# Two decoder layers on eight cores: issue order from a table, attention scores in larger pieces, expert sums on TensorE

## The edit

- A table `STEPS` gives the tick of every piece of every stage on every engine, and stages interleave; `ZEROS` gives the number of zero matmuls at each place (`le_sums` is not read by any of them).
- `ml`: scores of the four sequences of a group in one piece; queries are no longer masked per head pair, the matmuls use 32-row tiles instead; gates and scans lie on 4 x 32 partitions; exponential and weighing take one operation per group; two constant loads (`argL`, `argR`) are gone, and GpSimd builds both arguments and the masked keys.
- `at`: scores and values per pair of sequences instead of per half pair; the scaled base of the residual moves from VectorE to ScalarE.
- `le`: VectorE multiplies and accumulates its 12 experts one by one in fused operations, ScalarE weighs its 8, TensorE adds these with the bias in PSUM by matmuls with the identity; GpSimd has no work. `dve.tensor_tensor` adds of folds, bias and result become one add per group.

```diff
+STEPS = {
+    "la": {
+        "pe": {
+            "project": (1, 3, 7, 14),
+            "sums": (4, 9, 16, 21),
+            "final": (10, 18, 26, 32),
+            "norm": (0, 2, 5, 11),
+            "out": (6, 13, 20, 24),
+            "weigh": (8, 15, 22, 29),
+        },
...
+    "ml": {
+        "pe": {
+            "scores": (25, 36, 45, 51),
+            "values": (33, 34, 40, 42, 47, 48, 56, 57),
+            "floor_turn": (28, 37, 43, 49),
+            "gates": (19, 30, 39, 44),
+            "q_turn": (17, 27, 35, 41),
+            "k_turn": (12, 23, 31, 38),
+        },
...
+    "le": {
+        "pe": {
+            "experts": (271, 274, 276, 278, 281, 282, 284, 285, 289, 288, 293, 300, 296, 302, 304, 308, 309, 310, 311, 313),
+            "parts": (280, 295, 303, 312),
+            "bias": (287, 298, 305, 314),
+            "sums": (290, 292, 299, 301, 306, 307, 315, 316),
+        },
+        "act": {
+            "parts": (231, 238, 242, 246),
+            "products": (226, 232, 234, 236, 240, 241, 244, 245),
+        },
+        "dve": {
+            "products": (221, 222, 224, 228, 231, 234, 237, 239, 241, 244, 245, 246),
+            "add": (233, 238, 242, 247),
+        },
+    },
+    "zeros": {
+        "start": (16,),
+        "la_project": (3, 0, 0, 0),
+        "la_sums": (1, 0, 0, 1),
+        "la_final": (0, 0, 0, 0),
+        "la_out": (4, 0, 0, 0),
+        "la_weigh": (0, 0, 0, 0),
+        "ml_scores": (0, 0, 0, 0),
+        "ml_values": (0, 0, 3, 0, 0, 0, 0, 0),
+        "ml_floor": (0, 1, 4, 0),
+        "r0_turn": (5, 4, 8, 0),
+        "r0_logits": (1, 1, 0, 0),
+        "r1_turn": (1, 1, 0, 0),
+        "se_weight": (0, 0, 0, 0),
+        "at_turn": (1, 0, 0, 1, 0, 0, 0, 0, 0, 0, 0, 0, 0, 0, 0, 0, 0, 0, 0, 0, 0, 0, 0, 0, 0, 0, 0, 0, 0, 0, 0, 2),
+        "at_scores": (0, 0, 0, 0, 0, 0, 0, 0),
+        "at_rows": (0, 0, 0, 0, 0, 0, 0, 0),
+        "at_weigh": (0, 0, 0, 0, 0, 0, 0, 0),
+        "le_experts": (0, 0, 0, 0),
+        "le_sums": (3, 11, 9, 1),
+    },
+}
+ZEROS = STEPS["zeros"]
+
+
+def due(ticks, t):
+
+    return [n for n, at in enumerate(ticks) if at == t]
...
-        for r in only(t, ROWS):
-            j, u, b, bank = r // NB, r // NB % 2, r % NB, row_b[r % BANKS]
-            if r == 0:
-                g.idle.work(pe, bank, 8)
-            if b == 0:
-                pe.wait_ge(qG_done, HP * j + HP)
-                pe.wait_ge(kE_done, 2 * j + 2)
-                pe.wait_ge(argL_done, 2 * j + 2)
-                pe.wait_ge(argR_done, HP * j + HP)
-            g.idle.work(pe, bank, IDLE)
-            pe.matmul(s_ps[r % BANKS], kE[:, u, b, :, :], qG[:, u, :, SEQ * b:SEQ * b + SEQ], start=True, stop=True)
-            pe.matmul(e_ps[r % BANKS], argL[:, u, b, :, :], argR[:, u, b, :, :], start=True, stop=False)
-            pe.matmul(e_ps[r % BANKS], g.ident16[:, :], causal[:, :].unsqueeze(1).to_broadcast([P, HP, SEQ]),
-                      start=False, stop=True).then_inc(scores_ready, 1)
-            bank.left = (c_done, r + 1)
-        for r in only(t - VALUES, ROWS):
-            j, u, b, n = r // NB, r // NB % 2, r % NB, r // BPT
-            q = slice(SEQ * (r % BPT), SEQ * (r % BPT) + SEQ)
+        for j in due(on_pe["scores"], t):
+            u = j % 2
+            g.idle.work(pe, row_b[0], ZEROS["ml_scores"][j])
+            pe.wait_ge(kE_done, 2 * j + 2)
+            pe.wait_ge(qT_done, j + 1)
+            for b in range(NB):
+                row_b[b].claim(pe)
+            for b in range(NB):
+                for hp in range(HP):
+                    f = slice(2 * HD * hp, 2 * HD * hp + 2 * HD)
+                    pe.matmul(s_ps[hp][:, SEQ * b:SEQ * b + SEQ], kE[f, u, b, :, :], qT[f, u, SEQ * b:SEQ * b + SEQ],
+                              start=True, stop=True, tile_position=(2 * HD * hp, 0), skip_group_check=True)
+            for b in range(NB):
+                pe.matmul(e_ps[b], g.ident16[:, :], causal[:, :].unsqueeze(1).to_broadcast([P, HP, SEQ]),
+                          start=True, stop=False, skip_group_check=True)
+            pe.wait_ge(argL_done, j + 1)
+            for b in range(NB):
+                r = slice(GW * b, GW * b + GW)
+                pe.matmul(e_ps[b], argL[r, u, :, :], ones_hp[r, :, :], start=False, stop=False,
+                          tile_position=(GW * b, 0), skip_group_check=True)
+            pe.wait_ge(argR_done, j + 1)
+            for b in range(NB):
+                r = slice(GW * b, GW * b + GW)
+                mm = pe.matmul(e_ps[b], ones_h2[r, :, :], argR[r, u, :, :], start=False, stop=True,
+                               tile_position=(GW * b, 0), skip_group_check=True)
+            mm.then_inc(scores_ready, 1)
+            for b in range(NB):
+                row_b[b].left = (c_done, j + 1)
+        for n in due(on_pe["values"], t):
+            j, k = n // TG, n % TG
+            u = j % 2
+            g.idle.work(pe, out_b[k], ZEROS["ml_values"][n])
+            pe.wait_ge(c_done, j + 1)
+            if k == 0:
...
             g.tables.use(act, Tables.EXP_LN)
             act.activation(fl[:, j % 2, :, :], fl_ps, ACT.Exp, scale=-1.0).then_inc(fl_done, 1)
-        for r in only(t - EXP, ROWS):
+        for j in due(on_act["exp"], t):
             g.tables.use(act, Tables.EXP_LN)
-            act.wait_ge(scores_ready, r + 1)
-            if r >= BANKS:
-                act.wait_ge(c_done, r - BANKS + 1)
-            act.activation(dE[:, r % BANKS, :, :], e_ps[r % BANKS], ACT.Exp).then_inc(exps_done, 1)
-        for j in prepared(t, "args"):
+            act.wait_ge(scores_ready, j + 1)
+            if j >= 1:
...
-            dve.wait_ge(exps_done, r + 1)
-            if r >= BANKS:
-                dve.wait_ge(pv_done, r - BANKS + 1)
-            dve.tensor_tensor(cT[:, r % BANKS, :, :], s_ps[r % BANKS], dE[:, r % BANKS, :, :], ALU.mult).then_inc(c_done, 1)
-        for j in only((t - LAST) // NB, N) if (t - LAST) % NB == 0 else ():
+        for j in due(on_dve["weigh"], t):
+            dve.wait_ge(exps_done, j + 1)
+            if j >= 1:
+                dve.wait_ge(pv_done, TG * j)
+            dve.tensor_tensor(cT[:, :, :, :], s_all, dE[:, :, :, :].rearrange("p b h s -> p h b s"), ALU.mult).then_inc(c_done, 1)
+        for j in due(on_dve["last"], t):
...
+        for j in due(on_act["base"], t):
+            if causal(j):
+                act.wait_ge(r_step, 2 * j + 2)
+                act.wait_ge(an_done, TG * j + TG)
+                for k in range(TG):
+                    m = TG * j + k
+                    act.activation(g.x[:, m, :], g.x[:, m, :], ACT.Identity, bias=base[:, 1, k:k + 1],
+                                   scale=base[:, 0, k:k + 1]).then_inc(base_done, 1)
...
-        for k, half in halves(t, 0):
+        for k in due(on_pe["scores"], t):
             j = k // PPG
             u = j % 2
-            if k % PPG == 0 and half == 0:
-                g.idle.work(pe, s_b[0], 3 if j < 3 else 0)
+            if k % PPG == 0:
+                g.idle.work(pe, s_b[0], ZEROS["at_scores"][j])
                 pe.wait_ge(km_done, j + 1)
                 pe.wait_ge(mask_done, M // 2 * (j + 1))
-            for gr in range(GH * half, GH * half + GH):
+            for gr in range(G):
                 s_b[gr].claim(pe)
-                if causal(j):
+            if causal(j):
+                for gr in range(G):
                     pe.matmul(s_b[gr].ap[:, 0:W], g.ident16[:, :], cm[:, :].unsqueeze(1).to_broadcast([P, M, SEQ]),
                               start=True, stop=False, skip_group_check=True)
-            for gr in range(GH * half, GH * half + GH):
+            for gr in range(G):
                 f = slice(M * HD * gr, M * HD * gr + M * HD)
                 for i in range(BPT):
                     b = k % PPG * BPT + i
                     mm = pe.matmul(s_b[gr].ap[SEQ * i:SEQ * i + SEQ, 0:W], ra[f, u, 0, SEQ * b:SEQ * b + SEQ], km[f, u, b, :, :],
                                    start=not causal(j), stop=True, tile_position=(M * HD * gr, SEQ * i), skip_group_check=True)
-            mm.then_inc(s_ready, 1)
-            for gr in range(GH * half, GH * half + GH):
-                s_b[gr].left = (sub_done, 2 * k + half + 1)
-        for j in group(t, -6):
-            g.idle.work(pe, f0, 4 if j < 3 else 0)
+            mm.then_inc(s_ready, 2)
+            for gr in range(G):
+                s_b[gr].left = (sub_done, 2 * k + gr // GH + 1)
+        for j in due(on_pe["rows"], t):
...
-
-    def pool(pool, t):
-        for n in tile(t, PAIR):
-            p, sum_ = prod[:, n % 2, :, :], acc[:, n % 2, :]
-            if n >= 2:
-                pool.wait_ge(fold_done, (n - 1) * 2)
-            pool.wait_ge(dve_prod, n * 3 + 1)
-            pool.wait_ge(act_prod, n * 2 + 1)
-            pool.tensor_tensor(sum_, p[:, 0, :], p[:, 1, :], ALU.add).then_inc(acc_done, 4 if n == LAST else 1)
-            if n == LAST:
-                continue
-            pool.wait_ge(acc_done, n * 4 + 1)
```

(165 more changed lines are left out.)

734 lines of the change are left out of this document (397 added, 337 removed).

## What the kernel has to compute

```python
x = x + L0_attn(ln(x))              # 16 heads of 8, rope, relu(q), relu(k), linear attention, @ Wo
x = x + L0_xattn(ln(x), ctx, ctx)   # mLSTM cell, 8 heads of 16: gates from q,k,v; log_D = tril(cs_t - cs_s) + ig_s
                                    # C = qk/sqrt(16) * exp(log_D - max); h = C/max(|sum C|, exp(-max)) @ v; layer norm
x = x + L0_ffn(ln(x))               # 8 experts, top 2 of softmax(x @ gate), silu-gated, hidden 96, plus 2 shared
x = x + L1_attn(ln(x))              # x' = ln(x) again; 16 heads of 8, rope, causal softmax, residual on the normed x
x = x + L1_xattn(ln(x), ctx, ctx)   # 16 heads of 8, softmax over the 64 context tokens
# L1_ffn: router of gelu(x @ wg1 + bg1) @ wg2 + bg2, softmax over 20 experts, top 2; dense over all experts:
y = sum(gates[:, e] * (xf @ We[e] + be[e]) for e in range(20));  x = x + y
```

## Where the time went without the edit

| | before |
|---|---|
| median of 3 runs | 327.43 us |
| profiled execution, its own time | 321.96 us |
| its span, slowest core (all cores 316.1 to 319.2) | 319.2 us |
| TensorE (PE) busy | 288.9 us, 90% |
| its weight loads (PEld) | 179.1 us, 56% |
| VectorE (DVE) busy | 228.3 us, 72% |
| ScalarE (ACT) busy | 166.0 us, 52% |
| GpSimd (POOL) busy | 104.9 us, 33% |
| granted TensorE clock, share of full, by core | 0.968 to 0.984 |
| chain that ended last | PE 56%, DVE 25%, DMA 6%, issue 6%, ACT 5% |

### One profiled run, no edit

The page is one execution under the profiler, slowest core; times in us unless marked ns, Lnnn a source line. Parts: engine busy times, 40 slices in busy tenths (PEclk is TensorE's granted clock), DMA queues, the critical chain, the costliest instruction groups (busy, mean ns, idle before and its releaser), DMA issues.

```text
span 319.2 us, 5975 instructions; the slowest of 8 cores (316.1 to 319.2 us)
## 1 busy us (share of the span) xinstructions
PE 288.9 (90%) x2045; PEld 179.1 (56%) x2045; DVE 228.3 (72%) x644; ACT 166.0 (52%) x418; POOL 104.9 (33%) x148
## 2 busy tenths in 40 slices
PE   8697899999869899998988999999999999989691
PEld 3364445656647688774555667766756454434230
DVE  2577646794898756868779576487587359899966
ACT  3347546443276533323474675889757373638150
POOL 7444256734032000224404120222100073757460
PEclk9999999999979999999999999999998799999967
DMA  7995000000000000000000000000000000000000
GB/s 183 275 361 203 1 3 0 2 0 1 2 0 0 4 0 0 2 0 1 2 0 2 2 1 2 3 0 2 3 2 2 0 3 0 0 16 1 16 2 33
DMA packets 2290, 9.02 MB, mean 28 GB/s; under 512 B 260, under 2 KB 1284, under 8 KB 1836
## 3 DMA queue, kind: packets, MB, share of 16 engines
q1 hardware_dynamic: 1972, 7.98, 7.7%
q10 hardware_dynamic: 288, 0.66, 0.9%
HBM read 8.12 MB, written 0.52 MB: 27 GB/s over the span
## 4 chain that ended last, share of the span: by engine, by line
PE 56%; DVE 25%; DMA 6%; issue 6%; ACT 5%; SPq 1%; DVEq 0%; ACTq 0%
PE psum L62 8%; PE psum L918 7%; PE psum L1413 7%; DMA pack_late<-in_late 6%; PE psum L1249 4%; PE psum L1197 3%; PE psum L948 3%; PE psum L531 3%; PE psum L546 3%; PE psum L1178 2%; DVE at_nm L1311 2%; PE psum L530 2%; DVE le_prod L1469 2%; DVE r_pre L807 2%; DVE at_prob L1315 2%
## 5 line engine op out<-in xcount | busy, mean ns | idle before, releaser
L62 PE MATMUL psum<-idle_zeros 128*128 128x512 bf16 x185 | 55.8, 401 | 9.6 <-DVE se_rest L978 2.5
L1413 PE MATMUL psum<-pack_last,r_xT 128*128 128x512 f32 x80 | 42.8, 671 | 3.3 <-DVE le_prod L1469 3.0
L918 PE MATMUL psum<-r_xT,pack_late 128*128 128x256 f32 x128 | 33.3, 384 | 0.9 <-DVE se_hid L969 0.9
L62 PEld LDWEIGHTS psum<-idle_zeros 128*128 128x128 bf16 x185 | 17.2, 102 | 28.2 <-issue 7.3
L1413 PEld LDWEIGHTS psum<-pack_last,r_xT 128*128 128x128 f32 x80 | 15.6, 211 | 19.0 <-issue 13.7
L918 PEld LDWEIGHTS psum<-r_xT,pack_late 128*128 128x128 f32 x128 | 23.6, 193 | 4.2 <-DVE se_hid L969 1.3
L1135 ACT ACTIVATE at_prob<-at_prob 128x512 f32<-128x512 f32 x32 | 20.0, 626 | 8.9 <-DVE at_prob L1315 8.6
L1401 ACT ACTIVATE le_prod<-psum,r_rw 128x128 f32<-128x128 f32 x64 | 17.9, 368 | 13.0 <-DVE r_rw L799 9.5
L1436 POOL TENSOR_TENSOR le_acc<-le_prod 128x512 f32<-128x512 f32 x8 | 10.1, 1266 | 42.7 <-ACT le_prod L1401 27.1
L1140 ACT ACTIVATE at_pT<-psum 128x512 f32<-128x512 f32 x32 | 19.0, 593 | 8.8 <-PE psum L1178 8.6
L1469 DVE TENSOR_TENSOR le_prod<-psum,r_rw 128x512 f32<-128x512 f32 x24 | 16.2, 687 | 10.1 <-PE psum L1413 9.5
(11 more groups left out here) (225 smaller groups left out, 588.1 us busy)
## 6 DMA issues: line engine op xcount, KB each, us to landing
pack_late<-in_late SPq DMA_DIRECT2D x1, 2924.0 KB, 20.5
pack_last<-in_last SPq DMA_DIRECT2D x1, 1400.5 KB, 23.9
ctx_rows<-in_ctx_rows SPq DMA_DIRECT2D x1, 1024.0 KB, 11.8
x<-in_x SPq DMA_DIRECT2D x4, 128.0 KB, 6.2
ctx_tokens<-in_ctx SPq DMA_DIRECT2D x1, 512.0 KB, 21.5
out<-x SPq DMA_DIRECT2D x4, 128.0 KB, 1.7
pack_mid<-in_mid SPq DMA_DIRECT2D x1, 431.0 KB, 7.5
pack_early<-in_early ACTq DMA_DIRECT2D x1, 392.0 KB, 6.7
```

Of the source, the lines that this page charges most:

```text
L62: pe.matmul(bank.ap, self.zeros[:, :], self.zeros[:, :].unsqueeze(1).to_broadcast([P, 4, P]), start=True, stop=True)
L918: mm = pe.matmul(bank.ap[:, TOK * half:TOK * half + TOK], w1[:, half, unit, :], xT[:, TOK * k:TOK * k + TOK], start=True, stop=True)
L1413: pe.matmul(bank.ap, xT[:, P * n:P * n + P], we[:, c, :], start=True, stop=True).then_inc(e_ready, 1)
```

## Timing with the edit

Run time went down by 19.5%.

The kernel takes 262.44 us (median of 4 runs, 261.79 to 263.51) against 327.72 us for the kernel before beside it (4 runs, 325.15 to 350.4): ratio 0.8046, 95% interval 0.7979 to 0.8114. The ratio is taken over fast runs alone, as any kernel on all 8 cores has a slower state at times and the run of 350.4 us was in it. The profiled execution is the one the page shows; its cores span 256.7 to 260.8 us at granted clocks of 0.98 to 1.00.

The account below looks back on a forecast made before the run. The prediction took TensorE to bound the kernel on paper, with VectorE as full once the zeros are gone. It summed 327.4 - 11 (zeros) - 5 (mLSTM rows) - 4 (expert end) - 4 (order) = 303 us, range 287 to 318 us.

Parts of the forecast that it names:

- The zeros give back 18 us by the chain's share, 11 us after waits: TensorE's queue: 127 fewer zero matmuls save 18 us at most, 11 us once some turn into waits for VectorE or ScalarE.
- The table's order fills gaps, 4 us: Router and attention stages: the table overlaps stages more freely, which should fill gaps there; 4 us saved.
- GpSimd leaves the path, and the expert stage is even on VectorE: Expert stage: VectorE's 96 fused products take 27 to 30 us against 16.5 plus about 15 us before: even.
- VectorE limits the expert stage, and its end is 4 us shorter: Expert stage: VectorE limits TensorE despite some 18 us of added sums; the end, 14.2 us before, gets 4 us shorter.
- Four rows of mLSTM scores together overlap, 5 us: mLSTM stage: four rows issued together in narrow row tiles should overlap, saving 5 us for 16 rows beyond the zeros.
- with fewer zeros the clock falls in the gaps, 333 us: TensorE: half speed over a tenth of the span gives back some 30 us, ending at 333 us; slower by over 1%: 0.07.

## Review

### Why the prediction was wrong

**The direction was right, the size not: 303 us forecast, 262.4 us measured.** The main cause of the 65 us is that the new order, with the pieces cut for it, keeps TensorE occupied with real work. About half of the gain, 32 us, is that order and these pieces; the other half, 31 us, is that 127 zero matmuls could then go without the clock falling. Real work fills 224.9 of 260.8 us of the span after, 86%, against 233.1 of 319.2 us before, 73%. Two runs show the two halves. The kernel before with 58 zero matmuls instead of 185 took 357.0 us against 324.2 us, with granted clocks of 0.82 to 0.89 in the profiled execution and 0.50, the lower of its two levels, for 20 us on end, after a stretch in which TensorE was busy 13.2 of 20 us. The kernel after with 185 took 292.3 us, where the kernel after itself would by its ratio take 260.9 us on that chip. So 127 zero matmuls save 33 us in the old order and cost 31 us in the new one. With the new pieces put in the old order, 58 zeros gave a clock of 0.84 to 0.87 and 353.8 us, so the cheaper pieces alone do not hold the clock. How much of that low clock is the old order and how much the waits that the larger pieces meet there (12.9 and 6.8 us for the score banks) is open.

**"The zeros give back 18 us by the chain's share, 11 us after waits": this step failed.** It took the zero matmuls' 8% of the chain as a ceiling and discounted it for waits: a share read from the old order, taken as a price for the new one. Their cost in the new order, measured by putting them back, is 31 us, near the 37.4 us of busy time that they then brought: TensorE's idle time grew by 0.6 us only, so hardly any of the zeros stood where a wait would have been. The forecast treated the zeros and the order as two terms to add; they are one.

**"The table's order fills gaps, 4 us": this step failed with it.** With 185 zeros in both, the new kernel is 292.3 us and the old 324.2 us, 32 us for order and pieces together. Two pieces below have prices that sum to 23 us in the new order. That leaves some 9 us for the order's own filling, the mLSTM pieces and the expert sums on TensorE together; on TensorE the last two nearly cancel in busy time (15.7 us less, 15.6 us more). How the 9 us divide was not isolated, and the prices are not strictly additive.

**"Attention scores per pair" had no term in the sum.** With the pairs split into halves again, and a piece of other work between them, the kernel took 269.8 us, 9 us more, and the score matmuls' busy time went from 11.0 back to 21.1 us at the same 399 to 400 ns each. They use 32 rows of the array and 64 columns, four row tiles for a pair against two for half a pair, and those run side by side. The mLSTM stage was forecast with this overlap; the same sight was not carried to attention. The Trainium skill, "TensorE: Matmul & The Clock Gate", Part 3 on packing small matmuls, says that small matmuls placed in different 32x32 tiles of the array run concurrently; the trace agrees: pieces of the chain have 0.62 us for sixteen of these instructions issued together, after, and 0.59 us for eight, before.

**"GpSimd leaves the path, and the expert stage is even on VectorE": this step failed by what it put at nothing.** The trade of operations was near enough: 96 fused ones took 26.3 us (forecast 27 to 30), and with the adds around them the stage's own operations fell from 33.8 to 28.0 us. What was missed: GpSimd's additions of 1.27 us stretched VectorE's small operations of the router that runs beside the stage. (Of the 29.8 us that VectorE lost over the whole kernel, another 7.3 us are the mLSTM gates and scans, 13.8 us before and 6.5 us now that they lie on 128 partitions.) In the kernel before the chain that ended last went through them:

```profile
293.39 0.88 DVE r_ex L823
294.26 1.23 DVE r_eq L806
295.50 0.02 issue
295.52 1.36 DVE r_pre L807
296.88 0.02 issue
296.90 1.28 DVE r_pick L808
```

Undisturbed, as in the kernel after, these take 0.19 to 0.24 us. With 27 GpSimd additions put back beside the new expert stage, their result used by nothing, the kernel took 275.1 us, 14 us more, and VectorE's busy time rose by 11.2 us; the stretch from the first linear expert matmul to the end went from 61.0 back to 72.4 us, where the kernel before has 72.8 us. The rival, that TensorE alone bounds the end and VectorE has room, is out. The Trainium skill, "SBUF — State Buffer", section "Who interferes with whom", says that a VectorE instruction with two SBUF inputs contends with a GpSimd instruction that reads SBUF. The rows agree: operations on two SBUF tiles grew to 1.2 or 1.4 us, the one with an operand in PSUM stayed at 343 ns.

**"VectorE limits the expert stage, and its end is 4 us shorter": the limit was wrong, the end near.** From the first linear expert matmul to the end TensorE is busy 58.3 of 61.0 us and VectorE 40.8 us, so TensorE is the fuller engine there, and VectorE holds it up only where its operations are stretched. The end, from the first weighed product of the last two tiles to the last add, took 11.8 us against 14.2 us: 2.4 us less.

**"Four rows of mLSTM scores together overlap, 5 us": right in kind.** The score work of four rows takes 2.7 us on the chain, where one row's exponent matmul and its zeros took 1.2 us. Zeros apart, TensorE's busy time for the scores fell from 25.1 to 14.5 us. What that is worth in time was not measured alone.

**The rival, "with fewer zeros the clock falls in the gaps, 333 us": the mechanism is real, the place was wrong.** It struck the old order with fewer zeros (357 us) and the new pieces in the old order (354 us). In the new kernel the clock was 0.98 to 1.00: between 20 and 40 us TensorE is busy 19.1 us with 0.4 us of zeros, where before 17.1 us held 6.4 us of zeros. The forecast should have asked what fills those stretches: the share of real work in them shows it.

**Left open:** the order's worth by itself, and whether the 58 zeros that remain are needed: the old pieces in the new order and the new kernel without zeros were not run. The new pieces at the old places were slower (361.4 us with 185 zeros) than the old pieces there, as TensorE then waited 12.4 and 5.2 us for VectorE to free the score banks, which is partly the way they were placed.

### What to carry to other kernels

Filler matmuls have no fixed price. Count TensorE's real work apart from them, as a share of each stretch: where the rest was idle time, as in the old order here, taking them out lowered the clock and cost 33 us; where the order of work filled the stretch, each cost 0.25 us, most of its duration, so change the order first and the fillers with it. And before an engine's added work is called free because it is off the path, look at the longest times of the small operations beside it: a median of 0.24 us with a maximum of 1.35 us is a neighbour's work on the path.

### What the runs showed that was not expected

- Fewer instructions made a slower kernel: 127 matmuls of zeros less, 33 us more, with 55.3 us added to the other matmuls of the profiled core at the lower clock.
- A late wait is paid twice. GpSimd additions put beside the new expert stage stretched VectorE by 11 us and cost 14 us: TensorE had to wait, and soon after 3 us in which it was busy 0.38 us its clock stood at 0.50, near the end, where the kernel after has the full clock.
- In the new pieces at the old places, 185 zeros held the clock no better than 0.87 to 0.91 and the kernel was 8 us slower than with 58: there zeros waited 5.7 us for ScalarE themselves. Zeros that stand behind a wait in the queue did not fill it.
